# Row sums of the band weights taken by ACT instead of DVE, and placed later, in an eight-core network kernel

## The edit

DVE's absolute values and their sum are replaced by one activation on ACT with the function Abs and an accumulated sum; it stands behind ACT's keys of image 0. The bound by EPS and the reciprocal stay on DVE, and stand behind `for_values(1)`, in front of the first maxima. The masked key bias comes directly behind the fold. `w_row` is a new semaphore from ACT to DVE.

```diff
--- before.py
+++ after.py
@@ -255,7 +255,7 @@
 
         names = """ld_xw ld_x ld_vec ld_wqkv ld_wrow ld_con ld_w96 ld_w128 ld_wfc out_done mean_made vb_zero xq_zero tap w_tot
             ld_band
-            a_sq a_var a_ln a_rs a_xn w_fold w_inv w_sums w_rec w_abs w_norm m1_fold
+            a_sq a_var a_ln a_rs a_xn w_fold w_row w_inv w_sums w_rec w_abs w_norm m1_fold
             b_qk b_kn b_qn b_v b_q b_kh b_kb b_ka b_kp b_va b_s b_mx b_sub b_exp b_pt b_pta b_ptd b_sums b_ln b_rs b_o b_ao b_pb b_pbs b_pr b_h
             c_sq c_var c_ln c_rs c_xn d_f1 d_g d_f2 d_x1 d_clip d_int d_gt d_qn d_hi d_lo diag_made
             f_c f_y f_pool g_mm g_cmb g_log g_lgs f_s
@@ -403,9 +403,12 @@
                                          ).then_inc(S["b_ka"], 1)
 
             act.wait_ge(S["b_kh"], 1)
-            for j in range(IMGS):
-                queries(j)
-                keys(j)
+            queries(0)
+            keys(0)
+            act.wait_ge(S["ld_wrow"], 16)
+            nc.scalar.activation(wabs[:, :], wrow[:, :], ACT.Abs, accum_out=wsum[:, 0:1]).then_inc(S["w_row"], 1)
+            queries(1)
+            keys(1)
 
             def exps(k):
                 act.wait_ge(S["b_sub"], k + 1)
@@ -555,11 +558,6 @@
             dve.wait_ge(S["ld_wqkv"], 16)
             nc.vector.tensor_scalar(wqkv[:, :], wqkv[:, :], v(V_N1), None, ALU.mult).then_inc(S["w_fold"], 1)
 
-            dve.wait_ge(S["ld_wrow"], 16)
-            link(nc.vector.scalar_tensor_tensor(out=wabs[:, :], in0=wrow[:, :], scalar=-1.0, in1=wrow[:, :], op0=ALU.mult, op1=ALU.max))
-            link(nc.vector.tensor_reduce(wsum[:, 0:1], wabs[:, :], AX.X, ALU.add))
-            link(nc.vector.tensor_scalar(wsum[:, 0:1], wsum[:, 0:1], EPS, None, ALU.max))
-            nc.vector.reciprocal(wsum[:, 1:2], wsum[:, 0:1]).then_inc(S["w_inv"], 1)
             nc.vector.tensor_scalar(bk_heads[:, :], v(V_HM, HEADS), v(V_BK), None, ALU.mult).then_inc(S["b_kh"], 1)
 
             def scaled(j):
@@ -585,6 +583,9 @@
             scaled(1)
             keys(1)
             for_values(1)
+            dve.wait_ge(S["w_row"], 1)
+            link(nc.vector.tensor_scalar(wsum[:, 0:1], wsum[:, 0:1], EPS, None, ALU.max))
+            nc.vector.reciprocal(wsum[:, 1:2], wsum[:, 0:1]).then_inc(S["w_inv"], 1)
 
             def maxima(k):
                 s3 = bank[SCORE[k]][:, :].rearrange("p (h n) -> p h n", h=HEADS)
```

## What the kernel has to compute

```python
h = _rms(x, norm1_w)                       # over channels, then windows of 8x8, shifted by 4
qkv = win @ w_qkv + b_qkv                  # 8 heads of 12 channels
attn = softmax(q @ k * scale); out = attn @ v
...
def nnmf_conv(x, w):                       # w = Wc, 96 x 16 x 3 x 3
    wp = jnp.abs(w)
    wp = wp / jnp.maximum(wp.sum(axis=(1, 2, 3), keepdims=True), EPS)
    ...                                    # 25 steps with wp and its transpose
```

## Baseline

| | before |
|---|---|
| median of 3 runs | 204.96 us |
| the profiled execution | 204.85 us |
| its span on the slowest core (core 7) | 203.1 us |
| spans of cores 0 to 7 | 201.2, 202.5, 201.7, 201.4, 202.5, 202.7, 201.9, 203.1 us |
| busy: PE, DVE, ACT, POOL | 188.6, 147.0, 104.3, 11.6 us |
| granted TensorE clock, each core | 1.000 |

### Its profile

How to read it: one execution, slowest core, us unless ns; L and a number is a source line. 1 busy time by engine, 2 the same in 40 slices (tenths; PEclk the granted TensorE clock), 3 DMA queues, 4 the chain that set the end, 5 groups by cost and what they waited for, 6 DMA issues and landing times.

```text
span 203.1 us, 12941 instructions; the slowest of 8 cores (201.2 to 203.1 us)
## 1 busy us (share of the span) xinstructions
PE 188.6 (93%) x5910; PEld 160.9 (79%) x5910; DVE 147.0 (72%) x614; ACT 104.3 (51%) x358; POOL 11.6 (6%) x23
## 2 busy tenths in 40 slices
PE   8999999898889999999999999999999999999994
PEld 6748579667778888988888889888888898888773
DVE  2699878786867777787777777877777778777521
ACT  2676674352455545445555454455554544555291
POOL 5360700000000000000000000000000000000000
PEclk9999999999999999999999999999999999999999
DMA  2790000000000000000000000000000000000001
GB/s 74 153 271 19 5 0 2 3 3 3 3 3 2 0 0 0 0 0 0 2 2 0 0 0 0 0 2 0 0 0 0 0 2 0 2 0 3 3 0 39
DMA packets 1489, 3.01 MB, mean 15 GB/s; under 512 B 288, under 2 KB 800, under 8 KB 1472
## 3 DMA queue, kind: packets, MB, share of 16 engines
q1 hardware_dynamic: 1360, 2.69, 5.2%
q10 hardware_dynamic: 112, 0.11, 0.2%
HBM read 2.60 MB, written 0.20 MB: 14 GB/s over the span
## 4 chain that ended last, share of the span: by engine, by line
PE 70%; ACT 13%; DVE 8%; issue 3%; DMA 3%; POOL 1%; SPq 0%; DVEq 0%; POOLq 0%
PE image L1079 25%; PE image L1060 20%; PE sums L1094 9%; ACT ry L493 4%; ACT ry L491 4%; DVE hf L835 3%; ACT sums L499 3%; PE image L1109 3%; ACT sums L497 2%; DMA vec<-in_vec 2%; PE image L1253 1%; DMA wrow<-in_wrow 1%; POOL kb L360 1%; PE image L1248 1%; PE image L1031 1%
## 5 line engine op out<-in xcount | busy, mean ns | idle before, releaser
L1060 PE MATMUL image<-hf,band 64*64 64x64 f32 x2352 | 60.9, 221 | 7.9 <-DVE hf L835 7.2
L1060 PEld LDWEIGHTS image<-hf,band 64*64 64x64 f32 x2352 | 52.0, 134 | 13.3 <-DVE hf L835 10.5
L1079 PE MATMUL image<-nf,band 64*64 64x64 f32 x2400 | 57.7, 221 | 0.8 <-DVE s L789 0.8
L1079 PEld LDWEIGHTS image<-nf,band 64*64 64x64 f32 x2400 | 52.2, 134 | 2.6 <-DVE s L789 0.9
L491 ACT ACTIVATE ry<-image 128x162 f32<-128x162 f32 (+1 forms) x96 | 26.2, 273 | 40.6 <-PE image L1060 39.1
L809 DVE SCALAR_TENSOR_TENSOR rt<-image,ry 128x162 f32<-128x162 f32 (+1 forms) x96 | 27.2, 283 | 21.6 <-ACT ry L493 19.0
L1094 PE MATMUL sums<-hf,con 128*64 128x64 f32 x600 | 33.1, 234 | 0.3 <-DVE hf L828 0.2
L493 ACT ACTIVATE ry<-ry 128x162 f32<-128x162 f32 (+1 forms) x96 | 29.3, 305 | 3.1
L835 DVE SCALAR_TENSOR_TENSOR hf<-sums,hf 128x128 f32<-128x128 f32 (+1 forms) x100 | 25.3, 254 | 6.1 <-ACT sums L499 5.5
L828 DVE SCALAR_TENSOR_TENSOR hf<-image,hf 128x128 f32<-128x128 f32 (+1 forms) x100 | 25.3, 254 | 5.8 <-PE image L1079 5.7
L1094 PEld LDWEIGHTS sums<-hf,con 128*64 128x64 f32 x600 | 23.5, 136 | 7.1 <-DVE hf L828 0.6
(11 more groups left out here) (185 smaller groups left out, 158.7 us busy)
## 6 DMA issues: line engine op xcount, KB each, us to landing
band<-in_band SPq DMA_DIRECT2D x1, 768.0 KB, 9.0
con<-in_con SPq DMA_DIRECT2D x1, 504.0 KB, 6.6
w<-in_w SPq DMA_DIRECT2D x1, 336.0 KB, 10.4
w<-in_w SPq DMA_DIRECT2D x1, 288.0 KB, 9.5
xw<-in_xw SPq DMA_DIRECT2D x1, 192.0 KB, 3.2
x<-in_x SPq DMA_DIRECT2D x1, 192.0 KB, 10.3
out<-out_t SPq DMA_DIRECT2D x2, 96.0 KB, 1.7
wqkv<-in_wqkv ACTq DMA_DIRECT2D x1, 108.0 KB, 3.4
```

The costliest lines, as they stand in the source:

```text
L1060: mm = nc.tensor.matmul(outer(out, dy, dx), band[rows, 1, c, n], square(hf[rows, j, c]), start=(n == 0), stop=(n == len(NEAR) - 1), skip_g ...
L1079: mm = nc.tensor.matmul(square(out), band[rows, 0, q, n], outer(nf[rows, j, q], dy, dx), start=(n == 0), stop=(n == len(NEAR) - 1), skip_g ...
```

## Timing with the edit

The edit hardly moved the run time (-0.45%).

| | before | after |
|---|---|---|
| median of 9 runs each | 204.71 us | 204.28 us |
| ratio after/before, 95% interval | | 0.9955 (0.9934 to 0.9976) |
| a second, separate comparison: medians of 16 and 12 runs | 205.09 us | 204.24 us |
| its ratio, 95% interval | | 0.9960 (0.9944 to 0.9976) |
| spans in that comparison: mean of all cores, mean of the slowest | 202.26, 203.28 us | 201.72, 202.47 us |

The kernel became faster by 0.4%. In the first comparison the medians lie 0.43 us apart, while the ratio says 0.9 us: two of its nine runs of before took 206.30 and 207.15 us and weigh on a mean. The second comparison has no such runs and says 0.8 us by both measures. One of the nine runs after took 215.28 us in a slower state of the chip (four cores at a granted clock of 0.86) and is left out of the ratio.

What follows compares the result with a forecast made beforehand. Each core was taken as bounded by its start-up chain (keys, first scores, maxima, softmax). Core 7 gains about 0.65 us, core 5 nothing, so the slowest span falls 0.4 us, to 204.6 in median time; predicted 204.55 us, range 204.1 to 205.0.

Steps and rivals of the forecast that it cites:

- `ks` could start 1.1 us earlier on the slowest core, but the scores only 0.7, since PE runs its fillers first: Core 7 start-up: `ks` near 6.65 us instead of 7.77; 0.4 of the 1.1 us stays behind PE's filler.
- The forecast 0.65: Core 7: about 0.65 us of the scores' possible 0.7 us advance should be kept downstream.
- The rest of the start-up follows that shift: Behind the first scores: maxima, exponents and transposes follow back to back, so core 7 keeps about 0.65 us.
- Some cores had no wait and gain nothing: Core 5, span 202.7 us: wrow landed early, scores start at 10.15 right behind the filler, so no gain.
- The maximum over the cores falls to about 202.6 to 202.7: Slowest-core span: falls from core 7's 203.1 us, with core 5 at 202.7 gaining nothing; 0.4 us gained.
- The two operations left in front of the maxima might cost 0.25 us on a core without slack: DVE before the maxima, core 5: two operations take about 0.4 us against 0.14 of room; maxima slip some 0.25.
- The 205.2 us given for this case: Kernel time forecast if a core whose maxima slip by some 0.25 us ends last.
- The row sum costs ACT nothing: ACT ahead of the second queries: the moved row sum falls into idle time, costing nothing.

## Afterwards

### Why the prediction was right in its mechanism and half the size

The measured outcome is a kernel 0.4% faster: 0.9960 (0.9944 to 0.9976) of before, about 0.8 us. Its main cause: in the kernel before, DVE held back the first keys (`ks`) until the load of `wrow` had landed and five small operations behind it were done (these took 1.06 us), and on five of eight cores the first scores on PE then started 0.2 to 0.7 us late. The change removes that wait from the start-up chain. Issuing the load earlier, with all five operations left where they were, gave the same ratio, 0.9964 (0.9948 to 0.9981). Issuing it later, behind the load of the constants `con`, made the kernel slower, 1.0185 (two runs, in part by a lower clock).

- **`ks` could start 1.1 us earlier on the slowest core, but the scores only 0.7, since PE runs its fillers first: right.** On core 7 `ks` came 1.17 us earlier against the start of the fillers. With the change the scores stand directly behind the fillers on all eight cores. From the fillers' end to the loop it takes 35.74 to 35.76 us on every core (the constant, below); the core that was slowest before took 36.55, so 0.8 us was waiting there. The forecast 0.65 was a little low.
- **The rest of the start-up follows that shift: right.** Nothing of the shift was lost between the scores and the loop: against the end of the fillers the scores of core 7 came 0.78 us sooner, and the loop 0.81.
- **Some cores had no wait and gain nothing: right.** Three cores took 35.75 or 35.76 us in the profile of before already.
- **"The maximum over the cores falls to about 202.6 to 202.7", so 0.4 us: wrong, and this is the step that failed.** It took the spans of one execution as the ones that set the median: the slowest core at 203.1, and behind it one without a wait at 202.7. Over many runs on one chip the slowest core averaged 203.28 us before and 202.47 after, 0.81 lower: each end was off by 0.2, and both errors made the forecast gain smaller. The mean over all cores fell by only 0.54. How late `wrow` lands changes with core and run. In the profile of before it held back the scores of cores 0, 1, 2, 4 and 7; in an execution with only the key bias moved ahead of that wait, those of cores 3, 4, 6 and 7. The change takes such late values away, and they count more in a maximum than in a mean. A kernel that loses the same on every core shows it from the other side: with all four row-sum operations late on DVE each core lost about 0.59 us, and its slowest core averaged 203.02, 0.31 below that of before, although its mean was only 0.12 below. Nor is 202.7 a floor: what a core takes from the loop to the end varies between 155.6 and 156.7 us in the profiles of before and after, and that core had the largest value of its profile, 156.72.
- **The two operations left in front of the maxima might cost 0.25 us on a core without slack: this did not happen.** The maxima start 1.17 to 1.19 us behind the scores instead of 1.12 or 1.13, 0.05 later, and at the loop even that is gone: 35.74 to 35.76 us with the two operations there, 35.75 or 35.76 before on the cores without a wait. The estimate took two fifths of the 1.06 us that five operations took, but the two are the short ones: from the start of the first to the maxima 0.25 us passed (10.53 to 10.78), not 0.4. The 205.2 us given for this case was not the sum for the core named either: 0.4 us less and 0.25 more than 204.96 is 204.8.
- **The row sum costs ACT nothing: right.** It took 0.31 and 0.19 us, and ACT still waited 0.59 us for the second queries behind it.

The parts of the change are not worth the same. The early key bias alone gave 0.9995 (0.9976 to 1.0013), no gain that can be told from none; DVE's first three keys took 1.77 us with it, where the slowest core of before had 1.38. The late place alone, with all four operations still on DVE, gave 0.9984 (0.9965 to 1.0002), which its interval does not tell from no gain: DVE has little room there, and the maxima start 1.84 us behind the scores. The row sum on ACT is what makes the late place nearly free. Six filler products instead of nine in the changed kernel gave 0.9956, the same as the change: DVE reaches the maxima hardly any sooner, so filler and DVE queue bound this stretch together.

Two things stay open. The first is why the first comparison's medians show only 0.43 us: its before ran at 204.71, that of the second at 205.09, while the changed kernel took 204.28 and 204.24. Whether `wrow` landed earlier in the first comparison was not tried. The second is the full size of the gain: the waits of the one profile of before lie 0.35 us over the constant in the mean, while the mean span of many runs fell by 0.54. That this profile has smaller waits than most is likely, but no second profile of before shows it.

### What to carry to other kernels

A wait for a load in front of an in-order engine's critical work can cost more than one profile shows where the time is a maximum over cores (0.8 us here, against 0.4 read from one profile): compare every core, from a common mark, and treat the wait as a spread. When one operation of a critical engine has to wait for a load that is needed much later, either issue that load earlier or move the operation; both were worth the same here. Before shortening a filler or a wait, look at the idle time of the next engine in front of the same point: here DVE's queue was full up to the maxima.

### What the runs showed of the hardware

**Keys of DVE and POOL side by side.** The three keys of DVE on image 0 took 1.38 us with POOL's three taking 2.09 or 2.10, or 1.77 us with POOL's 1.67; core 1 of before alone had 1.13. Operation views of DVE's keys (ns: minimum, median, maximum), before on core 0, before on core 5, and after on core 7:

```profile
L576 DVE TENSOR_SCALAR kb<-ks,vec x4: 404/516/642, 7.6 to 9.9; 96x256 f32<-96x256 f32 x4
```

```profile
L576 DVE TENSOR_SCALAR kb<-ks,vec x4: 537/641/642, 7.6 to 10.3; 96x256 f32<-96x256 f32 x4
```

```profile
L574 DVE TENSOR_SCALAR kb<-ks,vec x4: 538/641/642, 7.1 to 9.7; 96x256 f32<-96x256 f32 x4
```

The second form costs DVE 0.4 us before it goes on to image 1. All cores had it after the change and with the bias moved alone; before, only core 5 did. In the kernels that keep the bias operation directly in front of `ks`, the first form came where that operation was the last thing `ks` waited for, the second where ACT or PE released it last; one core of the kernel with the load issued early, where both came at the same 0.01 us, had the second. Which engine's key goes first does not tell the forms apart: POOL's first key starts 0.05 or 0.06 us ahead of DVE's in both (7.56 and 7.61 us on core 0 before, 7.54 and 7.59 on core 5). The cause is open. The Trainium skill, "SBUF — State Buffer", section "SBUF: two separate sides", says that VectorE (in its two-port mode) and GpSimd take a shared pair of ports as a lock for a whole instruction. The trace agrees in part, and no run here shows in which mode DVE was: in the second form both engines step in pace, 0.57 us from start to start on DVE and 0.56 on POOL; yet POOL's operations took 0.54 to 0.58 us there, so no full wait is seen on its side.

**The clock after an idle stretch.** With the load of `wrow` issued behind that of the constants `con`, PE of core 5 was idle for 2.79 us in front of the scores (10.43 to 13.22). The granted clock averaged 0.78 from 12 to 14 us, stood at 0.50, which is 1.2 GHz, from 14 to 18 us with PE busy again, and was back at 1.00 from 20 us on. That core took 41.86 us from the end of its fillers to the loop, 6.1 more than the 35.75 of the changed kernel and 3.3 more than its PE had waited for, and it ended at 208.0 us, while cores 4 and 6, whose PE waited only 1.3 and 1.7 us, kept 1.000 and ended at 203.5 and 203.2. The Trainium skill, "TensorE: Matmul & The Clock Gate", section "What's actually happening", says that the array's clock is gated to half after idleness and restored after sustained work; by that rule, this trace agrees. The length of the idle stretch does not order the cores, though: core 1 waited 2.23 us and was at 0.50 from 12.5 us, right after its scores had begun, while core 3 waited 4.13 us (9.36 to 13.49), was still granted 1.00 until 14 us, averaged 0.63 from 14 to 15 and stood at 0.50 from 15 to 16, with PE busy again.
